# Experts stage of a four-layer kernel: four experts' weights in spent key buffers, ten weight slots instead of fourteen, fills on VectorE

## The chip, the cores and the metric

The kernel runs on one core of a Trainium2 chip as a single launch. The metric is the device time of one execution in microseconds (us). Five engines take part: TensorE (PE), VectorE (DVE), ScalarE (ACT), GpSimd (POOL) and SyncE (SP), each with its own instruction stream that runs strictly in order, with semaphores between them. SP computes nothing: it starts transfers (DMA). An SP instruction that waits on a semaphore holds up every transfer that stands behind it in SP's stream.

## The reference, cut to what matters

Four layers run one after the other on `x` of shape (4, 512, 256): a cross attention with one head, an attention with gated experts, a cross attention with 16 heads over 1601 context rows and a mask, and a mixture of 32 experts. Each has a layer norm ahead of it and a residual sum behind it. The change touches the border between the last two. The last layer is:

```python
logits = x @ gate_weight.T
topw, topi = jax.lax.top_k(softmax(logits), 8)            # 8 of 32 experts for each token
topw = topw / topw.sum(-1, keepdims=True)
pos = (cumsum(oh, axis=0) * oh).sum(-1) - 1               # place of the token at its expert
buf = zeros((32, 256, 256)).at[flat_e, pos].set(flat_x, mode='drop')
gate, up = split(einsum('ech,efh->ecf', buf, gate_up_proj), 2, axis=-1)   # 192 + 192 columns
h = silu(gate) * up
eo = einsum('ecf,ehf->ech', h, down_proj)
tok_out = eo.at[flat_e, pos].get(mode='fill', fill_value=0)
out = (tok_out * flat_w[:, None]).reshape(N, 8, H).sum(1)
```

There are 2048 tokens and 32 experts with room for 256 tokens each, all in float32.

## The kernel before, in words

`attention_c` is the third layer. It walks 16 steps G (four batches of four groups of heads). The keys of one step lie in one of three slots of the tile `kS` (slot G % 3), so slot 1 is last read in step 13, slot 2 in step 14 and slot 0 in step 15. SP waits at the top of step G until the scores of step G-1 are done and then loads the keys of step G+2. The last steps load no keys.

`experts` is the fourth layer, with a part for each engine.

Routing. DVE normalises the last batch (line 135, `normalise`), PE turns it and computes the logits (lines 1979, 1986), DVE picks 8 experts for each token and computes the row of the DRAM table in which each token's copy belongs (`slot`, line 368). POOL then writes the tokens into that table with 32 indirect transfers (line 265), four for each of the 8 choices. A semaphore for each choice (`last[0]` to `last[7]`) tells when its four have landed. POOL zeroes two padding areas ahead of that, at lines 1925 and 1926.

The loop over experts. For expert e, PE does in this order: `turn(e)` is four transposes of the expert's 256 gathered rows (line 1997, from tile `e_buf`), then six gate and up products (line 2021, each recorded as two matmuls), then `turn(e + 1)`, and then `out_of(e - 1)`, the down products of the expert before (line 2007). `out_of` raises the semaphore `d_mm`. ACT copies the turned rows and applies silu (lines 2042, 2046), DVE multiplies (2072, 2073) and scales the result by the routing weight (2064), and POOL adds it into one of two DRAM arrays, `total` or `odd`, with two indirect adding transfers (1938). Each add to one array waits until the one before on the same array has landed. `HALF` says which array: even experts go to `total`, odd ones to `odd`, and the last three, 29 to 31, all to `odd`.

SP's order. SP loads the weights of the first ten experts (lines 1947 and 1948, 320 and 256 KB), then for e = 0, 1, 2, ...: the rows of expert e (`e_buf`, line 1959, 289 KB; the first eight wait for `last[e]`), and right behind it the weights of expert e + 10, into slot (e + 10) % 14 of the tile `e_w`. Weights of an expert i from 14 on wait until `d_mm` is at least i - 13, since that slot must be read out first:

```python
def load_weights(e):
    if e >= NW:
        sp.wait_ge(d_mm, e - NW + 1)
```

When all adds have landed, SP reads both arrays back (1966), DVE sums them (2080), and SP stores the output (1970).

Of the kernel before, what the change touches and what calls it, by code (L numbers as in the profile page):

```python
# [21 lines left out]
P = 128  # L22
# [33 lines left out]

WEIGHT, TOKEN = D, D + ED
ROW = TOKEN + 1
NW = 14
NE = 11  # L60
NO = 11
PRE = 10
FIRST_WEIGHTS = 4
ZFILL = NSLOT // S
TWO_ONES = float(np.array(0x3F803F80, np.uint32).view(np.float32))
# [1240 lines left out]
def attention_c(k, A):  # L1306
# [29 lines left out]
        eng.wait_ge(freed, before + (reads or all_of_it))  # L1336

    with ExitStack() as own:
        kS = k.sb(own, "kS", [P, NS, GH, SK + SK % 2], BF16)
        qS = k.sb(own, "qS", [P, NS, GH, S], BF16)  # L1340
        vaug = k.sb(own, "vaug", [P, 2, NKT, GH, VW])
        mp = k.sb(own, "d_mp", [P, NT, GH, 2])
# [24 lines left out]
        @block.sync  # L1367
        def _(sp):
            def load_x(b):
                if b >= 2:  # L1370
                    sp.wait_ge(n.normed, NT * (b - 1))
                if b >= 1:
                    sp.wait_ge(xb_done, b)
                sp.dma_start(x[:, :, :], k.x_mid[b]).then_inc(ld_x, 16)

            def load_late():
                sp.dma_start(k.boC[:, :], A["C_bo"].partition_broadcast(P)).then_inc(k.loaded_late, 16)
                sp.dma_start(k.woC[:, :, :], A["C_wo"].rearrange("(c p) n -> p c n", p=P)).then_inc(k.loaded_late, 16)
                sp.dma_start(k.wgD[:, :, :], A["D_wg"].rearrange("(c p) n -> p c n", p=P)).then_inc(k.loaded_late, 16)

            def load_k(G):
                b, g = divmod(G, NG)
                row = 0
                for i, w in ((0, 3), (1, 2), (2, 1)):
                    for j in range(w):
                        sp.dma_start(kS[(row + j) * DC:(row + j + 1) * DC, G % NS, :, 0:SK], k.k_parts[b, g, i].rearrange(
                            "(d h) s -> d h s", h=GH)).then_inc(ld_k[G % NS], 16)
                    row += w

            def load_q(G):  # L1390
                b, g = divmod(G, NG)
                if b >= 1:
                    sp.wait_ge(stored[g // 2], 32 * b)
                row = 0
                for w in (3, 2, 1):
                    sp.dma_start(qS[row * DC:(row + w) * DC, G % NS, :, :], k.q_parts[b, g, 0:w].rearrange(
                        "j (d h) s -> (j d) h s", h=GH)).then_inc(ld_q[G % NS], 16)
                    row += w

            def load_v(G):  # L1400
                b, g = divmod(G, NG)
                if G >= 2:
                    sp.wait_ge(v_ready, G - 1)
                else:
                    sp.wait_ge(v_pad, 4)
                cols = slice(GH * DC * g, GH * DC * (g + 1))
                sp.dma_start(vg[:, G % 2, 0:NKT - 1, :], k.v_all[b, :, 0:NKT - 1, cols]).then_inc(ld_v[G % 2], 16)
                sp.dma_start(vg[0:KW[-1], G % 2, NKT - 1, :], k.v_all[b, 0:KW[-1], NKT - 1, cols]).then_inc(ld_v[G % 2], 16)

            def load_maskN(b, t):  # L1410
                if NT * b + t >= 2:
                    sp.wait_ge(biasN, NT * b + t - 1)
                sp.dma_start(rawN[:, t % 2, :], A["mask"][b, t * P:(t + 1) * P]).then_inc(ld_maskN[t % 2], 16)

            def load_maskT(b, j):
                u, (i, w) = NP * b + j, pairs[j]
                if u >= 2:
                    sp.wait_ge(biasT, u - 1)
                rows = KW[i + w - 1]
                sp.dma_start(rawT[0:rows, u % 2, 0:w, :], A["maskT"][b, i * P:i * P + (w - 1) * P + rows].rearrange(  # L1420
                    "(w p) s -> p w s", w=w)).then_inc(ld_maskT[u % 2], 16)

            def store_q(b):
                for m in range(NC):
                    sp.wait_ge(split_q, 4 * (NC * (b - 1) + m + 1))
                    for a in range(2):
                        sp.dma_start(k.q_parts[b, 2 * m + a].rearrange("i p s -> p i s"),
                                     q3[a * GH * DC:(a + 1) * GH * DC, :, m, :]).then_inc(stored[m], 16)

            load_maskN(0, 0)  # L1430
            load_k(0)
            load_q(0)
            load_maskN(0, 1)
            load_late()
            load_x(0)
            load_v(0)
            load_maskT(0, 0)
            load_maskT(0, 1)
            load_maskN(0, 2)
            load_maskN(0, 3)  # L1440
            load_k(1)
            load_q(1)
            for j in range(2, NP):
                load_maskT(0, j)
            load_k(2)
            load_q(2)
            for G in range(NGB):
                b, g = divmod(G, NG)
                if G >= 1:
                    sp.wait_ge(s_mm, GH * NKT * G)  # L1450
                    if G + 2 < NGB:
                        load_k(G + 2)
                        load_q(G + 2)
                if G + 1 < NGB:
                    load_v(G + 1)
                if g == 0 and b + 1 < NB:
                    load_x(b + 1)
                if g == 0 and b >= 1:
                    read_of(sp, ("f", b - 1, 1))
                    r.keep(sp, b - 1)  # L1460
                if g == 1 and b + 1 < NB:
                    load_maskN(b + 1, 0)
                    load_maskN(b + 1, 1)
                    store_q(b + 1)
                if g == 2 and b + 1 < NB:
                    load_maskT(b + 1, 0)
                    load_maskT(b + 1, 1)
                    load_maskN(b + 1, 2)
                    load_maskN(b + 1, 3)
                if g == 3 and b + 1 < NB:  # L1470
                    for j in range(2, NP):
                        load_maskT(b + 1, j)
# [409 lines left out]
def experts(k, A, out):  # L1882
# [8 lines left out]
                                  "copied", "padded", "summed", "warm"))  # L1891
    F2 = FD - P
    ROUTED = 16 * (ZFILL + NB + 2) + 16 * NT * KD * (NB - 1)
    HALF = [1 if e >= ED - 3 else e % 2 for e in range(ED)]
    BEFORE = [HALF[0:e].count(HALF[e]) for e in range(ED)]
    LOGIT, XT = 5, 6
    with ExitStack() as own:
        r = Route(k, own, "r")
        turns = r.xT[:, :, :].rearrange("p c s -> p (c s)").rearrange("p (a c s) -> p a c s", a=2, c=NC)
        w = k.sb(own, "e_w", [P, NW, 2 * NC * FD + 2 * D])  # L1900
        up = w[:, :, 0:2 * NC * FD].rearrange("p i (c n) -> p i c n", c=NC)
        down = w[:, :, 2 * NC * FD:].rearrange("p i (j n) -> p i j n", j=2)
        buf = k.sb(own, "e_buf", [P, NE, 2, ROW])
        bT = k.sb(own, "e_bT", [P, 2, NC, CAP])
        sg = k.sb(own, "e_sg", [P, 2, 2, CAP])
# [12 lines left out]
        def _(g):  # L1918
# [3 lines left out]
            g.tensor_tensor(m.rstd[:, :], m.var[:, :], m.minus_half[:, :], ALU.pow).then_inc(r.n.rstd, 1)  # L1922
            g.wait_ge(k.scattered, ROUTED)
            r.tokens(g)
            g.memset(hT[F2:P, :, 1, :], 0.0).then_inc(padded, 1)
            g.memset(down[F2:P, :, 1, :], 0.0).then_inc(padded, 1)
            g.wait_ge(r.slotted, 1)
            g.wait_ge(r.weight, 1)
            g.wait_ge(r.n.normed, NT)
# [13 lines left out]
        def _(sp):  # L1943
            def load_weights(e):
                if e >= NW:
                    sp.wait_ge(d_mm, e - NW + 1)
                sp.dma_start(w[0:F2, e % NW, :], A["D_w0"][e]).then_inc(ld_w[e % NW], 16)
                sp.dma_start(w[F2:P, e % NW, 0:2 * NC * FD + D], A["D_w1"][e]).then_inc(ld_w[e % NW], 16)

            sp.dma_start(k.total[S * (NB - 1):S * NB].rearrange("(t p) d -> p t d", p=P), k.xl[:, :, :]).then_inc(r.kept, 16)  # L1950
            for e in range(PRE):
                load_weights(e)
            sp.wait_ge(k.scattered, ROUTED)
            for e in range(ED):
# [2 lines left out]
                if e >= NE:  # L1957
                    landed(sp, e - NE)
                sp.dma_start(buf[:, e % NE], k.table[e * CAP:(e + 1) * CAP].rearrange("(p s) d -> p s d", p=P)).then_inc(ld[e % NE], 16)
                if e + PRE < ED:  # L1960
                    load_weights(e + PRE)

            for half, total in enumerate((k.total, k.odd)):
                sp.wait_ge(k.added[half], 32 * HALF.count(half))
# [9 lines left out]
        def _(pe):  # L1974
# [26 lines left out]
            def out_of(e):  # L2001
# [3 lines left out]
                for s in range(2):  # L2005
                    for j in range(2):
                        mm = pe.matmul(ps[:, 6 + e % 2, s * D:(s + 1) * D], hT[:, e % 2, j, s * P:(s + 1) * P],  # L2007
                                       down[:, e % NW, j, :], start=j == 0, stop=j == 1)
                mm.then_inc(d_mm, 1)

            turn(0)
            pe.wait_ge(padded, 2)
            for e in range(ED):
                pe.wait_ge(ld_w[e % NW], 32 * (e // NW + 1))
                pe.wait_ge(bT_ev, e + 1)
                if e >= 2:
                    pe.wait_ge(h_done, 2 * (e - 1))

                for bank, half, cols, done in ((2, 0, 0, None), (2, 1, 2 * P, g_mm), (4, 0, P, u_mm)):
                    for c in range(NC):  # L2020
                        mm = pe.matmul(ps[:, bank + e % 2, half * CAP:(half + 1) * CAP], up[:, e % NW, c, cols:cols + P],  # L2021
                                       bT[:, e % 2, c, :], start=c == 0, stop=c == NC - 1)
                    if done:
                        mm.then_inc(done, 1)
# [25 lines left out]
        def _(v):  # L2050
# [4 lines left out]
            r.shift(v, LOGIT)  # L2055
            r.choose(v)
            r.places(v, LOGIT)

            def read_out(e):
                v.wait_ge(d_mm, e + 1)  # L2060
# [22 lines left out]
class Row(Build):  # L2083
# [74 lines left out]
    def late(self, ctx):  # L2158

        self.xl = self.sb(ctx, "xl", [P, NT, D])  # L2160
        self.woC = self.sb(ctx, "woC", [P, NC, D])
        self.wgD = self.sb(ctx, "wgD", [P, NC, ED])
        self.boC = self.sb(ctx, "boC", [P, D])
# [81 lines left out]
```

## Time and profile before

| | us |
|---|---|
| median of 3 runs | 2313.02 |
| lowest and highest | 2308.89, 2313.45 |
| the profiled execution, its device time | 2306.31 |
| its span, first to last instruction | 2304.5 |

| engine | busy us | share |
|---|---|---|
| PE | 2128.6 | 92% |
| DVE | 1272.5 | 55% |
| ACT | 784.1 | 34% |
| POOL | 624.3 | 27% |

The shares are means over the whole program. The change acts in its last 225 us, and there the rows of single stretches tell more: what PE does without a gap, when SP starts each transfer, and how long it takes to land. In the rows "PEclk" or "clock" is the TensorE clock that was granted, as a share of 2.4 GHz (0.50 is 1.2 GHz). SPq marks the issue of a transfer by SP. "us to landing" is counted from the start of the issue until the data is there.

### The profile page before, as it was taken

The numbers are of one execution on the slowest core, as the hardware profiler recorded it, in microseconds if no ns is written. First come the engines' busy times: TensorE is split into PE (matmuls) and PEld (weight loads), VectorE is DVE, ScalarE is ACT, GpSimd is POOL, SyncE is SP. The second block draws the span as 40 slices with busy tenths as digits, with TensorE's granted clock in tenths as the row PEclk, the third lists the DMA queues.
The fourth block names the chain that finished last, engine by engine and source line by source line (L and its number), as shares of the span: only waits on it lengthen the run. The fifth ranks groups of instructions, "written<-read, shape, count | busy, mean of one in ns | idle before, by whom it ended". The sixth has DMA issues, their size and how long they took to land. (4 is left out here: it accounts for less than half of the span.)

```text
span 2304.5 us, 27811 instructions
## 1 busy us (share of the span) xinstructions
PE 2128.6 (92%) x10471; PEld 1185.2 (51%) x10584; DVE 1272.5 (55%) x2608; ACT 784.1 (34%) x1534; POOL 624.3 (27%) x574
## 2 busy tenths in 40 slices
PE   6999999999999999999869989999999999994994
PEld 3666666756675667656513333333333333323883
DVE  3424664366535664466477677666766766702332
ACT  2412111221122211222105555555655555561220
POOL 4320001300010000000150444128522831505773
PEclk9999999999999999999959999999999999996997
DMA  8861000100010000000183464335434432007995
GB/s 291 215 194 47 1 1 19 65 8 1 1 47 29 1 1 10 1 1 1 29 190 56 128 200 91 73 64 136 99 74 84 114 75 46 24 1 182 237 197 145
DMA packets 105629, 182.92 MB, mean 79 GB/s; under 512 B 38663, under 2 KB 67157, under 8 KB 104728
## 3 DMA queue, kind: packets, MB, share of 16 engines
q1 hardware_dynamic: 87096, 151.15, 26.8%
q0 software_dynamic: 18400, 30.00, 5.3%
q8 instruction: 84, 1.38, 0.3%
q14 instruction: 49, 0.40, 0.1%
HBM read 125.29 MB, written 65.25 MB: 83 GB/s over the span
## 5 line engine op out<-in xcount | busy, mean ns | idle before, releaser
L1781 DVE CUSTOM_DVE_ANT_0 ps<-ps,maskN 128x801 f32<-128x801 f32 (+1 forms) x512 | 502.0, 1011 | 185.4 <-PE ps L1578 177.2
L1754 ACT ACTIVATE d_prob<-ps 128x512 f32<-128x512 f32 (+1 forms) x832 | 471.5, 596 | 380.5 <-PE ps L1602 378.1
L1602 PE MATMUL ps<-qS,kS 99*128 99x512 bf16 (+1 forms) x832 | 317.7, 382 | 7.9 <-issue 4.4
L1578 PE MATMUL ps<-kS,qS 96*128 96x512 bf16 (+2 forms) x1024 | 271.2, 347 | 37.7 <-DMA qS<-q_parts 22.0
L1601 PE MATMUL ps<-maskT,identb 128*128 128x512 bf16 (+1 forms) x751 | 290.5, 387 | 11.2 <-ACT d_prob L1754 11.2
L779 PE MATMUL ps<-oxB,og_or_pT 128*128 128x256 f32 x1024 | 244.9, 383 | 0.0
L796 PE MATMUL ps<-vxB,b_xT 128*128 128x512 f32 x512 | 241.1, 594 | 0.0
L1601 PEld LDWEIGHTS ps<-maskT,identb 128*128 128x128 bf16 (+1 forms) x832 | 81.8, 98 | 282.3 <-ACT d_prob L1754 196.7
L1614 PE MATMUL ps<-d_prob,vaug 128*32 128x512 f32 (+1 forms) x1664 | 224.5, 606 | 0.0
L566 POOL COPY val_or_prob<-val_or_prob 128x64 f32<-128x64 f32 x128 | 30.2, 236 | 655.5 <-DVE val_or_prob L1023 655.5
L779 PEld LDWEIGHTS ps<-oxB,og_or_pT 128*128 128x128 f32 x1024 | 186.1, 190 | 32.1 <-issue 8.3
L1578 PEld LDWEIGHTS ps<-kS,qS 96*128 96x128 bf16 x1024 | 95.6, 99 | 189.6 <-DVE d_mp L1781 47.1
L902 ACT ACTIVATE prob_or_gate<-ps,b_mx 128x512 f32<-128x512 f32 (+3 forms) x128 | 66.4, 525 | 289.8 <-DVE b_mx L1010 289.8
L1019 DVE TENSOR_TENSOR val_or_prob<-ps,b_gm 128x512 f32<-128x512 f32 x128 | 88.5, 692 | 129.3 <-PE ps L796 129.3
L265 POOL DMA_INDIRECT table<-xr,slot x128 | 125.6, 981 | 49.5 <-issue 36.8
L1023 DVE TENSOR_REDUCE val_or_prob<-val_or_prob 128x64 f32<-128x512 f32 x128 | 132.5, 1035 | 4.4
L796 PEld LDWEIGHTS ps<-vxB,b_xT 128*128 128x128 f32 x512 | 93.8, 190 | 77.5 <-issue 66.8
L1088 DVE TENSOR_TENSOR og_or_pT<-b_oT,ps 128x512 f32<-128x512 f32 x128 | 82.2, 684 | 66.9 <-remote 49.3
L1518 POOL TENSOR_SCALAR maskT<-c_rawT 128x1024 bf16<-128x1024 int32 (+1 forms) x28 | 94.8, 3384 | 28.7 <-DMA c_rawT<-in_maskT 14.1
L615 PE MATMUL ps<-og_or_pT,a_ctxN 128*128 128x128 f32 (+1 forms) x832 | 98.7, 277 | 0.0
L615 PEld LDWEIGHTS ps<-og_or_pT,a_ctxN 128*128 128x128 f32 (+1 forms) x832 | 96.7, 194 | 1.5 <-issue 1.5
L585 PE MATMUL ps<-a_ctxT,a_qk 128*128 128x512 f32 (+1 forms) x256 | 93.4, 512 | 0.9 <-PEq L92 0.9
(275 smaller groups left out, 2676.1 us busy)
## 6 DMA issues: line engine op xcount, KB each, us to landing
kS<-k_parts SPq DMA_DIRECT2D x96, 200.1 KB, 7.3
c_rawN<-in_mask SPq DMA_DIRECT2D x16, 800.5 KB, 7.0
c_rawT<-in_maskT SPq DMA_DIRECT2D x24, 512.0 KB
e_w<-in_D_w SPq DMA_DIRECT2D x32, 320.0 KB, 5.0
k_parts<-x_k SPq DMA_DIRECT2D x16, 600.4 KB
table<-xr POOLq DMA_DIRECT2D x16, 578.0 KB
e_buf<-table SPq DMA_DIRECT2D x32, 289.0 KB, 5.3
e_w<-in_D_w SPq DMA_DIRECT2D x32, 256.0 KB, 6.0
```

What stands on the lines that cost most here:

```text
L265: g.indirect_dma_start(out=k.table[:, :], out_offset=bass.IndirectOffsetOnAxis(ap=k.slot[:, j:j + 1], axis=0), in_=k.xr[:, t, :], in_offse ...
L615: mm = pe.matmul(ps[:, 6, m * P:(m + 1) * P], k.ctxNA[0:KW[i], i, m * P:(m + 1) * P], pT[0:KW[i], i, :], start=i == 0 and m == 0, stop=i = ...
L779: mm = pe.matmul(ps[:, 6 + t // 2, (t % 2) * D:(t % 2 + 1) * D], og[:, h % 2, j, t * P:(t + 1) * P], oxB[:, h, j, :], start=first and t % ...
L796: mm = pe.matmul(ps[:, bank, :], xTB[:, c, t * P:(t + 1) * P], vxB[:, c, h, :], start=c == 0, stop=c == NC - 1)
L1023: v.tensor_reduce(val[:, t, h % 2, 0, :], tmp[:, u % 2, :].rearrange("p (e d) -> p d e", e=EB), AX_X, ALU.add).then_inc(val_sum, 1)
L1518: g.tensor_scalar(maskT[0:KW[i], i:i + w, :], rawT[0:KW[i], u % 2, 0:w, :], 0.0, MASKED, ALU.is_equal, ALU.mult).then_inc(biasT, 1)
L1578: mm = pe.matmul(ps[:, 4 + 2 * (m % 2) + a, 0:w], qS[0:KROWS, G % NS, h, t * P:(t + 1) * P], kS[0:KROWS, G % NS, h, at:at + w], start=True ...
L1601: pe.matmul(ps[0:w, h % 2, :], k.identb[0:w, 0:w], maskT[0:w, i, :], start=True, stop=False)
L1602: pe.matmul(ps[0:w, h % 2, :], kS[0:KROWS + 3, G % NS, h, i * P:i * P + w], qS[0:KROWS + 3, G % NS, h, :], start=False, stop=True).then_in ...
L1614: mm = pe.matmul(ps[VW * h:VW * (h + 1), ACC, :], vaug[0:w, G % 2, i, h, :], prob[0:w, T % 2, h, :], start=i == 0, stop=i == NKT - 1)
L1754: nc.scalar.activation(prob[0:w, T % 2, h, :], ps[0:w, h % 2, :], ACT.Exp, scale=SCALE_C).then_inc(exped, 1)
L1781: v.tensor_tensor_reduce(banks, banks, maskN[:, t, MO[half]:MO[half] + w], 1.0, -3.0e38, ALU.add, ALU.max, mp[:, t, h, half:half + 1]).the ...
```

## The change

The tile `kS` now lives until the end of the program, and four experts' weights are laid into its slots 1 and 2 (`k.we`). SP loads experts 0 and 1 in step 14 of `attention_c` and 2 and 3 in step 15. In `experts`, the tile `e_w` shrinks from 14 slots to 10. SP loads experts 4 to 7 ahead of the scatters, and behind the rows of expert e it loads the weights of expert e + 8. The wait in `load_weights` keeps its text, with `NW` now 10. The zero fills move from POOL to DVE, behind the routing, and cover the four new areas as well. `HALF` now alternates to the end, so expert 30 goes to `total`.

```diff
-NW = 14
+NW = 10
-PRE = 10
+PRE = 8
+KEPT = 4
...
+                for e in range(KEPT):
+                    if G == NGB - NG // 2 + e // 2:
+                        sp.dma_start(k.we[e][0:FD - P, :], A["D_w0"][e]).then_inc(k.loaded_late, 16)
+                        sp.dma_start(k.we[e][FD - P:P, 0:2 * NC * FD + D], A["D_w1"][e]).then_inc(k.loaded_late, 16)
...
-    HALF = [1 if e >= ED - 3 else e % 2 for e in range(ED)]
-    BEFORE = [HALF[0:e].count(HALF[e]) for e in range(ED)]
+    HALF = [e % 2 for e in range(ED)]
+    BEFORE = [e // 2 for e in range(ED)]
+    COMING = [min(ED, PRE + e) for e in range(ED + 1)]
...
-            g.memset(hT[F2:P, :, 1, :], 0.0).then_inc(padded, 1)
-            g.memset(down[F2:P, :, 1, :], 0.0).then_inc(padded, 1)
...
-            for e in range(PRE):
+            for e in range(KEPT, COMING[0]):
                 load_weights(e)
...
-                if e + PRE < ED:
-                    load_weights(e + PRE)
+                for i in range(COMING[e], COMING[e + 1]):
+                    load_weights(i)
...
-            pe.wait_ge(padded, 2)
+            pe.wait_ge(padded, 2 + KEPT)
+            pe.wait_ge(k.loaded_late, 16 * (3 + 2 * KEPT))
             for e in range(ED):
-                pe.wait_ge(ld_w[e % NW], 32 * (e // NW + 1))
+                if e >= KEPT:
+                    pe.wait_ge(ld_w[e % NW], 32 * (e // NW + (e % NW >= KEPT)))
...
             r.places(v, LOGIT)
+            v.memset(hT[F2:P, :, 1, :], 0.0).then_inc(padded, 1)
+            v.memset(w[F2:P, :, at + D:], 0.0).then_inc(padded, 1)
+            for e in range(KEPT):
+                v.memset(down(e, 1)[F2:P, :], 0.0).then_inc(padded, 1)
```

SP in the loop over experts, before. The rows of expert 3 (`last3`) to expert 6 (`last6`) with the weights behind each; the first weights that wait are those of expert 14, behind the rows of expert 4. The name `nq_xT_a` is that of an earlier phase's semaphore with the same number; here it is `d_mm`.

```order
L1959 DMA e_buf<-table 128x578 [waits last3]
L1947 DMA e_w<-in_D_w0 64x1280
L1948 DMA e_w<-in_D_w1 64x1024
L1959 DMA e_buf<-table 128x578 [waits last4]
L1947 DMA e_w<-in_D_w0 64x1280 [waits nq_xT_a]
L1948 DMA e_w<-in_D_w1 64x1024
L1959 DMA e_buf<-table 128x578 [waits last5]
L1947 DMA e_w<-in_D_w0 64x1280 [waits nq_xT_a]
L1948 DMA e_w<-in_D_w1 64x1024
L1959 DMA e_buf<-table 128x578 [waits last6]
```

The same place after, from the rows of expert 1 on; `a_ld_vx` is `d_mm` here.

```order
L1973 DMA e_buf<-table 128x578 [waits last1]
L1961 DMA e_w<-in_D_w0 64x1280
L1962 DMA e_w<-in_D_w1 64x1024
L1973 DMA e_buf<-table 128x578 [waits last2]
L1961 DMA e_w<-in_D_w0 64x1280 [waits a_ld_vx]
L1962 DMA e_w<-in_D_w1 64x1024
L1973 DMA e_buf<-table 128x578 [waits last3]
L1961 DMA e_w<-in_D_w0 64x1280 [waits a_ld_vx]
L1962 DMA e_w<-in_D_w1 64x1024
L1973 DMA e_buf<-table 128x578 [waits last4]
```

The first weights that wait for `d_mm` now stand behind the rows of expert 2, not 4, and they are expert 10's.

DVE behind the routing of the last batch, after; `slot` is what POOL's scatters wait for. Before, the row behind `slot` was the first product of the loop (line 2072 there), and the fills stood on POOL ahead of its scatters.

```order
L367 MAX r_nearest<-r_key 128x8 x3
L369 TENSOR_SCALAR slot<-r_nearest 128x32 [waits na_rstd]
L2074 MEMSET e_hT 64x2x256
L2075 MEMSET e_w 64x10x256
L2077 MEMSET kS 64x256 x4
L2092 TENSOR_TENSOR e_hT<-e_sg,ps 128x256 [waits a_s_mm,a_ld_ctx]
```

Six fills now stand between `slot` and the first product of expert 0.

## Rows read from the trace of the kernel before

**Rows 1.** Busy time by stretch: us, each engine's busy time, clock, DMA share, GB/s.

```profile
2128.20:2232.80 104.60, 104.60 (x529) 92.17 (x529) 37.86 (x88) 26.05 (x44) 74.84 (x53) 1.00 1.00 228
```

**Rows 2.** Waits of SP, 2112 to 2215: total us, times, longest.

```profile
SPq L1947 <- PE ps L2007: 40.0, 14, 3.0
```

**Rows 3.** Waits of PE, 2112 to 2272.

```profile
PE ps L1997 <- DMA e_buf<-table: 18.4, 1, 18.4
```

**Rows 4.** Timeline of one turn of the loop: start us, us, engine, line.

```profile
2147.25 0.47 SPq L1947 DMA_DIRECT2D e_w<-in_D_w  x1
...
2148.39 0.61 SPq L1959 DMA_DIRECT2D e_buf<-table  x1
...
2149.64 0.60 PE L1997 MATMUL ps<-ident,e_buf 128*128 128x128 f32 x4
...
2150.08 1.89 PE L2007 MATMUL ps<-e_w,e_hT 128*128 128x256 f32 x8
...
2152.00 0.47 SPq L1947 DMA_DIRECT2D e_w<-in_D_w  x1
...
2154.40 0.60 PE L1997 MATMUL ps<-ident,e_buf 128*128 128x128 f32 x4
```

**Rows 5.** Timeline of SP, weights of expert 10 and rows of expert 1.

```profile
2112.59 0.47 SPq L1947 DMA_DIRECT2D e_w<-in_D_w  x1
...
2114.38 0.34 SPq L1959 DMA_DIRECT2D e_buf<-table  x1
```

**Rows 6.** DMA issues, size, us to landing: issue at 2114.38; at 2139.15; from 2144.4 to 2210.

```profile
e_buf<-table SPq DMA_DIRECT2D x1, 289.0 KB, 4.5
...
e_buf<-table SPq DMA_DIRECT2D x1, 289.0 KB, 2.7
...
e_buf<-table SPq DMA_DIRECT2D x15, 289.0 KB, 5.8
```

**Rows 7.** Timeline of PE, matmuls at full clock and at half.

```profile
2050.66 1.99 PE L1662 MATMUL ps<-woC,d_oT 128*128 128x256 f32 x8
...
2077.07 3.61 PE L1662 MATMUL ps<-woC,d_oT 128*128 128x256 f32 x8 [0.77 <-ACT d_oT L1733]
...
2115.15 1.12 PE L1997 MATMUL ps<-ident,e_buf 128*128 128x128 f32 x4 [18.43 <-DMA e_buf<-table]
```

**Rows 8.** Busy time by stretch as in rows 1, around changes of the clock.

```profile
2074.00:2076.00 2.00, 0.96 (x7) 0.78 (x8) 0.68 (x2) 0.00 (x0) 0.00 (x0) 1.00 0.00 0
2076.00:2078.00 2.00, 1.23 (x5) 0.89 (x4) 0.00 (x0) 0.59 (x1) 0.00 (x0) 0.75 0.00 0
...
1188.00:1190.00 2.00, 1.70 (x5) 0.26 (x4) 2.00 (x5) 0.00 (x0) 0.00 (x0) 0.50 1.03 287
...
2118.00:2120.00 2.00, 2.00 (x6) 1.62 (x5) 0.00 (x0) 0.00 (x0) 1.63 (x2) 0.50 1.06 238
```

**Rows 9.** Timeline of POOL, the larger of its two fills.

```profile
2085.30 3.23 POOL L1926 MEMSET e_w<- 64x3584 f32 x1
```

**Rows 10.** Instructions of line 135 on DVE: ns least, median, most.

```profile
L135 DVE TENSOR_SCALAR xr<-xl,norm_nd_mv,norm_nd_rstd x4: 397/570/3251, 2084.8 to 2088.9; 128x256 f32<-128x256 f32 x4
```

**Rows 11.** Chain that ended last, 2100 to 2130: the fourth scatter.

```profile
2103.63 8.49 DMA table<-xr,slot
```

**Rows 12.** DMA issue at 2111.30, the tenth scatter: us to landing.

```profile
table<-xr,slot POOLq DMA_INDIRECT x1, 3.5
```

**Rows 13.** Chain that ended last, its end: the last adds to odd.

```profile
2269.74 7.59 DMA odd<-e_o,e_buf
...
2280.72 3.72 DMA odd<-e_o,e_buf
...
2287.10 3.82 DMA odd<-e_o,e_buf
```

**Rows 14.** Timeline of SP, reading total back.

```profile
2268.58 1.76 SPq L1966 DMA_DIRECT2D e_sums<-total  x4
```

**Rows 15.** Groups by line on DVE: busy us, mean ns of one.

```profile
L234 DVE MEMSET xr<- 128x1152 f32 x1 | 1.0, 1018 | 1.0 <-PEq L2236 1.0
```

More of the change, by code:

```diff
@@ L1338, in attention_c @@
     with ExitStack() as own:
-        kS = k.sb(own, "kS", [P, NS, GH, SK + SK % 2], BF16)
+        kS = k.kS
         qS = k.sb(own, "qS", [P, NS, GH, S], BF16)
@@ L1900, in experts, with up, down @@
         w = k.sb(own, "e_w", [P, NW, 2 * NC * FD + 2 * D])
-        up = w[:, :, 0:2 * NC * FD].rearrange("p i (c n) -> p i c n", c=NC)
-        down = w[:, :, 2 * NC * FD:].rearrange("p i (j n) -> p i j n", j=2)
+        at = 2 * NC * FD
+        def up(e):
+            own_w = k.we[e][:, 0:at] if e < KEPT else w[:, e % NW, 0:at]
+            return own_w.rearrange("p (c n) -> p c n", c=NC)
+        def down(e, j):
+            own_w = k.we[e] if e < KEPT else w[:, e % NW]
+            return own_w[:, at + j * D:at + (j + 1) * D]
         buf = k.sb(own, "e_buf", [P, NE, 2, ROW])
@@ L1947, in load_weights @@
                 sp.dma_start(w[0:F2, e % NW, :], A["D_w0"][e]).then_inc(ld_w[e % NW], 16)
-                sp.dma_start(w[F2:P, e % NW, 0:2 * NC * FD + D], A["D_w1"][e]).then_inc(ld_w[e % NW], 16)
+                sp.dma_start(w[F2:P, e % NW, 0:at + D], A["D_w1"][e]).then_inc(ld_w[e % NW], 16)
             sp.dma_start(k.total[S * (NB - 1):S * NB].rearrange("(t p) d -> p t d", p=P), k.xl[:, :, :]).then_inc(r.kept, 16)
-            for e in range(PRE):
+            for e in range(KEPT, COMING[0]):
                 load_weights(e)
@@ L2007, in out_of @@
                         mm = pe.matmul(ps[:, 6 + e % 2, s * D:(s + 1) * D], hT[:, e % 2, j, s * P:(s + 1) * P],
-                                       down[:, e % NW, j, :], start=j == 0, stop=j == 1)
+                                       down(e, j), start=j == 0, stop=j == 1)
                 mm.then_inc(d_mm, 1)
             turn(0)
-            pe.wait_ge(padded, 2)
+            pe.wait_ge(padded, 2 + KEPT)
+            pe.wait_ge(k.loaded_late, 16 * (3 + 2 * KEPT))
             for e in range(ED):
-                pe.wait_ge(ld_w[e % NW], 32 * (e // NW + 1))
+                if e >= KEPT:
+                    pe.wait_ge(ld_w[e % NW], 32 * (e // NW + (e % NW >= KEPT)))
                 pe.wait_ge(bT_ev, e + 1)
@@ L2020, in _ @@
                     for c in range(NC):
-                        mm = pe.matmul(ps[:, bank + e % 2, half * CAP:(half + 1) * CAP], up[:, e % NW, c, cols:cols + P],
+                        mm = pe.matmul(ps[:, bank + e % 2, half * CAP:(half + 1) * CAP], up(e)[:, c, cols:cols + P],
                                        bT[:, e % 2, c, :], start=c == 0, stop=c == NC - 1)
@@ L2160, in late @@
         self.xl = self.sb(ctx, "xl", [P, NT, D])
+        self.kS = self.sb(ctx, "kS", [P, NS, GH, SK + SK % 2], BF16)
+        spare = [self.kS[:, 1 + e // 2].rearrange("p h s -> p (h s)").bitcast(F32) for e in range(KEPT)]
+        n = 2 * NC * FD + 2 * D
+        self.we = [m[:, e % 2 * n:(e % 2 + 1) * n] for e, m in enumerate(spare)]
         self.woC = self.sb(ctx, "woC", [P, NC, D])
```

## The prediction

> **What bounds the kernel now.** I read the last 225 us stage by stage, and first the busy time by stretch. From 2128.2 to 2232.8 PE is busy for all of 104.6 us at full clock [rows 1]. The reader should see that nothing else matters there: a turn of the loop takes 2154.40 - 2149.64 = 4.76 us, from one `turn` to the next [rows 4], and PE works through all of it. Then the waits. PE waits for `e_buf` only once, for the first expert [rows 3]. SP, by contrast, waits 14 times for line 2007, that is for `d_mm` [rows 2]. So SP's transfers are already paced by PE, at a distance that PE does not feel. Last comes the timeline of a turn, which gives that distance. At 2147.25 `d_mm` releases a weight load, and the rows of the next expert are issued 1.14 us behind it, at 2148.39 [rows 4]. The weights are those of expert 18, so `d_mm` had to be 5, and the rows are expert 9's. Their `turn` comes two whole turns after the one at 2149.64.
>
> **The change part by part.** The distance first, since it decides. `load_weights(i)` waits for `d_mm` of at least i - NW + 1. Before, the weights behind the rows of expert e are expert e + 10's, so the wait is for e + 10 - 13 = e - 3. After, they are expert e + 8's and the wait is for e + 8 - 9 = e - 1. The rows of expert e + 1 stand behind those weights in SP's stream. Before, they are issued once `out_of(e - 4)` has ended. After, only once `out_of(e - 2)` has. PE's order from there is the six products of expert e, then `turn(e + 1)`, which needs those very rows. Two turns, 9.5 us, of lead are gone. What is left is the time from a release of SP to the next `turn`: 2154.40 - 2152.00 = 2.40 us [rows 4].
>
> The tightened wait is thus at the head of a queue: behind it stand both weight transfers and the rows of the next expert, and PE waits for the rows. The weights themselves have over six turns to land and cost nothing.
>
> How long do the rows take from the release? Call it W. In the loop of before, the rows land 5.8 us after their issue (median of 15), which makes W 1.14 + 5.8 = 6.94 [rows 4, 6]. There each load runs into the one before it. The nearest row for a load that does not is the first pair: weights issued at 2112.59, rows at 2114.38, landing 4.5 us later [rows 5, 6], so W = 2114.38 + 4.5 - 2112.59 = 6.29, with POOL's transfers beside it as they will be after. The far bound below is the shortest landing of rows with no weights just ahead, 2.7, giving W = 1.14 + 2.7 = 3.84 [rows 6]. I take 6.29, since it has the same two transfers ahead of the same third. Every one of these is above 2.40, so PE must wait.
>
> From the landing the round closes like this: `turn(e + 1)`, then `out_of(e - 1)`, whose end raises `d_mm` and releases SP again. That is 2152.00 - 2149.64 = 2.36 us at full clock [rows 4]. A turn of the loop then takes W + 2.36 = 8.65 us, in place of 4.76. The products of expert e lie inside W and are hidden.
>
> The clock is the second unknown. PE would work 4.76 us of each 8.65 and wait for the rest. When PE's work thinned out at 2074 to 2076 (0.96 busy of 2.00), the clock fell within the next 2 us [rows 8], and at 2118 to 2120 it still stood at half although PE was then busy without a gap [rows 8]. At half clock eight matmuls of the down product's shape took 3.61 us against 1.99, and a `turn` 1.12 against 0.60 [rows 4, 7]. That adds 1.62 + 0.52 = 2.14 to the round: 10.79 us. Half clock in the products costs nothing, as W covers them. I take two thirds of the 2.14, since the drop follows a gap of this size but a turn whose products run slowly leaves a shorter gap to the next. So 8.65 + 1.43 = 10.08 us.
>
> How many turns? The coupling binds from the weights of expert 10 (behind the rows of expert 2) to those of expert 31 (behind the rows of expert 23), so it holds back the rows of experts 3 to 24: 22 turns. From expert 25 on no weights stand between, all rows start at once, and PE is back at 4.76. The loss is 22 x (10.08 - 4.76) = 117.0 us; between 22 x 3.89 = 85.6 at full clock and 22 x 6.03 = 132.7 at half. With W at 6.94 and half clock it would be 147.0, with W at 3.84 and full clock 31.7.
>
> The start. The fill on POOL took 3.23 us [rows 9] and one of the four normalisations on DVE took 3.251 us against a median of 0.570 [rows 10], while it ran. Without that fill the routing, and so `slot` and the scatters, come 2.7 us sooner. The fourth scatter took 8.49 us to land, behind ten experts' weights, where the tenth took 3.5 [rows 11, 12]. With four experts' weights in that queue I expect up to 5 us of that back. What is late next is POOL's own pace of four scatters for each choice, so not all of it reaches the third `turn`. I take 6 us, with bounds of 2.7 and 7.5.
>
> The fills now stand on DVE behind `slot`: 512 + 2560 + 4 x 256 = 4096 elements per lane, at 1018 ns for 1152 [rows 15] some 3.6 us. PE needs them only at expert 0's products, which wait for the scatters to land and for the rows after them. That cover exceeds 3.6 us. If it were gone, it would be 3.6 us once. The same row that shows a POOL fill holding up DVE raises the reverse, that DVE's fills hold up POOL's first scatters: 0 to 3.6 us. I take 0. The Trainium skill (SBUF — State Buffer, "Who interferes with whom") says a VectorE instruction with at most one SBUF input, outside the two-port modes, leaves GpSimd alone, and warns that two-port ones stop it from writing descriptors. By that the fills cost 0, and the sum stands; no row before shows a DVE fill beside a scatter.
>
> The early loads. Eight transfers go into slots that are spent, issued in the last two steps of the attention, behind everything else in SP's stream, so no one waits behind them. PE's new wait for them ends long before expert 0. I cost them at nothing.
>
> The end. Three adds to `odd` follow one another at the end of before; their last transfers take 7.59, 3.72 and 3.82 us, and the second lands at 2280.72 + 3.72, which is 7.1 us after the first at 2269.74 + 7.59 [rows 13]. With 30 on `total`, one such round goes. What is late next is that `total` is read back only after expert 30's add, not at 2268.58 [rows 14], and that this reading slows the last add as it slowed the first here (7.59 against 3.72). I take 6 us, bounds 0 and 9.
>
> **The sum.** -6 - 6 + 117.0 = +105 us. Against the profiled execution's 2306.31 that is 2411.3. The median of the runs shown is 6.71 higher, which would give 2418.0. I take the middle, so a base of 2309.7, and forecast **2415 us**.
>
> **The rivals.** All on that base, with the 12 us of gains taken off.
>
> Full clock throughout: the gaps are too short for the clock to fall. For it: at 2074 to 2076 PE idled for half of the stretch and the clock was still granted in full [rows 8]. Time: 2309.7 - 12 + 85.6 = 2383.
>
> Half clock in every round: each wait puts the next round at 1.2 GHz. For it: at 1188 to 1190 PE was busy 1.70 of 2.00 and still stood at 0.50 [rows 8]. Time: 2309.7 - 12 + 132.7 = 2430. The Trainium skill (TensorE: Matmul & The Clock Gate, "HAM oscillation — how this bites in real kernels") tells of a loop that waits for a transfer in each tile and starts every tile at the slow clock. By that rule this case would be the likeliest.
>
> The loads land much faster once they no longer run into each other. Time at the far bound: 2309.7 - 12 + 31.7 = 2329.
>
> On the other side, faster: the rows land before PE asks. Place: `turn` of experts 3 to 24. The 12 us of gains win if the loss is under 12 / 22 = 0.55 us a turn, that is if W stays below 4.76 + 0.55 - 2.36 = 2.95 us, of which 1.14 is issue. That leaves 1.8 us for a landing whose shortest row is 2.7, and with 576 KB ahead of it 4.5 [rows 6]. Time without any wait: 2298. That the memory is freed but the distance stays, so that nothing changes at all, would need the wait to be written otherwise than it is.
>
> **How the numbers follow.** The forecast 0.52, full clock 0.18, half clock 0.20, fast landing 0.06, faster 0.04 (of which about a quarter within the bound of no change). A measurement of this kernel cannot tell less than 0.2%, some 4.6 us, from no change. So faster 0.03, same 0.01, slower 0.96. The range reaches from below the full clock case to above the half clock case, with W some tenths shorter or longer: 2370 to 2445.
>
> **What would show it.** In the profile after, PE's waits at `turn` for `e_buf` appear about 22 times and sum to 70 to 110 us, where there was one. The turns of experts 3 to 24 take 8.6 to 10.8 us and those from 25 on 4.76. SP waits for the down products at nearly every weight load. The granted clock between lies below 1.00. The normalisation on DVE shows no instruction of 3 us, the first scatter starts some 2.7 us sooner, and only one add to `odd` follows expert 29's. The prediction is wrong if PE shows no wait for `e_buf` in the middle of the loop, or if that wait is there and the turns are shorter than 8 us. The clock is wrong if it stays at 1.00 or lies at 0.50 throughout.

## The result and the profile after

The change made the kernel slower: a median of 2396.49 us (8 runs) against 2310.49 us (8 runs of the kernel before), ratio 1.0372 with a 95% interval of 1.0358 to 1.0386. That is 86 us more. The forecast was 2415, within 2370 to 2445.

The waits of the kernel after answer to [rows 2, 3]. First PE's, then SP's, from 2050 us to the end: engine and line, what was waited for, us in total, times, longest.

```profile
PE ps L2011 <- DMA e_buf<-table: 82.0, 24, 12.1
```

```profile
SPq L1961 <- PE ps L2021: 163.4, 22, 8.8
```

In this kernel line 2011 is `turn`, 2021 is `out_of`, 2037 the gate and up products, 1961 and 1962 the weights and 1973 the rows. PE waits for an expert's rows 24 times instead of once, and SP waits for the down products at 22 weight loads instead of 14. The longest of PE's waits is the first expert's. The others sum to 82.0 - 12.1 = 69.9 us, and the 22 of them that lie in the next stretch to 203.16 - 134.76 = 68.4.

The stretch from `turn(2)` to `turn(24)`, 22 turns, answers to [rows 1]; the second row is one of these turns. Columns as there.

```profile
2121.51:2324.67 203.16, 134.76 (x529) 108.02 (x529) 37.85 (x88) 26.02 (x44) 82.68 (x59) 0.87 0.60 125
2177.93:2186.04 8.11, 4.97 (x25) 4.11 (x25) 1.72 (x4) 1.18 (x2) 3.09 (x2) 1.00 0.68 141
```

22 turns took 203.16 us, 9.23 each, where 22 x 4.76 = 104.6 would have done. PE did the same work and was busy for 134.76 of it, at a mean clock of 0.87. The timeline of PE over two turns answers to [rows 4].

```profile
2168.53 0.66 PE L2011 MATMUL ps<-ident,e_buf 128*128 128x128 f32 x4 [3.28 <-DMA e_buf<-table]
2169.02 3.21 PE L2021 MATMUL ps<-e_w,e_hT 128*128 128x256 f32 x8
2172.02 3.17 PE L2037 MATMUL ps<-e_bT,e_w 128*128 128x256 f32 x12
2177.93 0.66 PE L2011 MATMUL ps<-ident,e_buf 128*128 128x128 f32 x4 [2.74 <-DMA e_buf<-table]
2178.42 1.89 PE L2021 MATMUL ps<-e_w,e_hT 128*128 128x256 f32 x8
2180.15 2.75 PE L2037 MATMUL ps<-e_bT,e_w 128*128 128x256 f32 x12
2186.04 0.73 PE L2011 MATMUL ps<-ident,e_buf 128*128 128x128 f32 x4 [3.14 <-DMA e_buf<-table]
```

The reader sees both kinds of turn. From 2168.53 the down products take 3.21 us, at half clock for the most part, and the turn is 9.40 us long. From 2177.93 they take 1.89, and it is 8.11 us long. The full 22 hold 7 turns with 1.89 and 15 with 3.05 to 3.58. SP's side of the same turn, and the landing of the rows issued from 2150 to 2250, answer to [rows 5, 6].

```profile
2172.26 0.47 SPq L1961 DMA_DIRECT2D e_w<-in_D_w  x1
2172.76 0.60 SPq L1962 DMA_DIRECT2D e_w<-in_D_w  x1
2173.41 0.59 SPq L1973 DMA_DIRECT2D e_buf<-table  x1
2180.34 0.47 SPq L1961 DMA_DIRECT2D e_w<-in_D_w  x1
```

```profile
e_buf<-table SPq DMA_DIRECT2D x11, 289.0 KB, 4.5
```

The release at 2172.26 leads to rows that are issued 1.15 us later and land 4.5 us after that (the median of 11), 5.65 us in all. Their `turn` starts at 2177.93, and 2.41 us behind that start, at 2180.34, SP is released again. Over all 22 turns, the timelines of SP and PE give 5.80 us in the mean from a release to the `turn` (5.44 to 6.48) and 3.43 from the `turn` to the next release: 2.41 or 2.42 in the 7 turns with 1.89, 3.57 to 4.11 in the other 15. The two sum to the 9.23.

The start of the stage, from the timeline of the kernel after, answers to [rows 9, 10]: the normalisation, then the fills on DVE beside POOL's first scatters.

```profile
2088.02 1.38 DVE L136 TENSOR_SCALAR xr<-xl,norm_nd_mv,norm_nd_rstd 128x256 f32<-128x256 f32 x4 [2.69 <-POOL norm_nd_rstd L1938]
...
2099.89 1.12 POOL L266 DMA_INDIRECT table<-xr,slot  x1 [11.86 <-DVE slot L369]
2100.17 2.19 DVE L2075 MEMSET e_w<- 64x2560 f32 x1 [0.48 <-issue]
2101.31 0.97 POOL L266 DMA_INDIRECT table<-xr,slot  x1 [0.30 <-issue]
2102.36 0.82 DVE L2077 MEMSET kS<- 64x256 f32 x3
2102.59 0.98 POOL L266 DMA_INDIRECT table<-xr,slot  x1 [0.31 <-issue]
```

All four normalisations take 1.38 us together. The scatters beside the fills take 0.97 and 0.98 us and start 1.28 us apart. The rows of expert 0 are issued once the first four scatters have landed. First the kernel before, the first scatter and these rows, then the rows here:

```profile
2099.65 1.12 POOL L265 DMA_INDIRECT table<-xr,slot  x1 [11.13 <-DVE slot L368]
...
2112.19 0.35 SPq L1959 DMA_DIRECT2D e_buf<-table  x1
```

```profile
2106.03 0.35 SPq L1973 DMA_DIRECT2D e_buf<-table  x1
```

That is 12.54 us before and 2106.03 - 2099.89 = 6.14 us here, 6.4 less. The end of the chain that ended last answers to [rows 13].

```profile
2372.62 8.59 DMA odd<-e_o,e_buf
2382.54 6.13 DMA e_sums<-odd
```

Put together, stage by stage. The stage's first transfer starts at 2086.14 here and at 2082.88 in the profile before, 3.3 us later. No edit explains that: this offset is there before any edited instruction runs (the last product of line 779, which is line 780 here, starts at 1141.0 before and at 1144.3 here), and over the profiles of this study the start lies anywhere from 2081.7 to 2087.2. From there to `turn(2)` it is 35.4 us against 43.0, 7.6 less: the scatters start 3.0 us sooner and take 6.4 us less to land, and of these 9.4 us 1.8 go again, 1.5 of them in PE's wait for the rows of expert 2. The 22 turns took 98.5 us more. From the last product to the end it is 28.3 against 32.3, 4.0 less. 3.3 - 7.6 + 98.5 - 4.0 = 90.2, the difference of the two spans (2394.7 and 2304.5).

### The profile page after: what moved, and what is told of

It is laid out like the page before. It is cut to its first block and busy times, and to the rows that moved or that the text cites. A ratio compares the mean times of both kernels' runs of the same rounds, so it can differ in the third digit from the quotient of the medians.

```text
span 2394.7 us, 27814 instructions
## 1 busy us (share of the span) xinstructions
PE 2162.1 (90%) x10471; PEld 1202.6 (50%) x10584; DVE 1272.9 (53%) x2614; ACT 783.4 (33%) x1534; POOL 620.7 (26%) x572
## 3 DMA queue, kind: packets, MB, share of 16 engines
q8 instruction: 84, 1.38, 0.2%
## 5 line engine op out<-in xcount | busy, mean ns | idle before, releaser
L2084 DVE TENSOR_SCALAR e_o<-ps,e_buf 128x256 f32<-128x256 f32 x64 | 28.0, 480 | 135.6 <-PE ps L2021 135.6
```

## The experiments

Theory: the lead of two turns that the rows of the next expert lost, because they stand behind a weight load that now waits for a product two turns later. Rivals: that the ten slots or the weights in the key buffers cost it in themselves; that the loss is proportional to the lead; and, for its size, that the clock has no part in it or that the place in the queue has none. Each ratio is to the kernel before as it ran beside the kernel in question; its median was 2308.91 us for the first four kernels below and 2310.30 for the last three.

**One number: how far ahead the weights are loaded.** Everything of the change stays but this, once with 6 and once with 7:

```diff
-PRE = 8
+PRE = 6
```

> The changed kernel with the weights of expert e + 6 behind the rows of expert e, so that the wait is for e - 3 again, as before the change; ten slots, early loads, fills and totals stay as changed. Lead theory: two turns (9.5 us) of lead return, PE waits for the rows of at most the first experts, the turns are 4.76 us, and only the gains at both ends are left: 2310.5 - 12 = about 2299 us (2294 to 2304). Rival, the smaller set of slots or the weights that lie in the key buffers cost the time themselves: 2350 us or more. Rival, too few weights ahead: PE waits at the weights of some experts, 2310 to 2330.

Measured: 2299.82 us, ratio to the kernel before 0.9962 (0.9948 to 0.9976). The waits of PE:

```profile
PE ps L2011 <- DMA e_buf<-table: 14.7, 3, 13.0
```

Of these the first expert's is 13.0, and two more sum to 1.7. The loss is gone with one number, and the time is 9 us below the kernel before, 0.4%. The 22 turns take 107.10 us here (from 2122.00 to 2229.10), against 104.6 before. So ten slots, weights in the key buffers and two experts' weights ahead of the scatters cost no more than these 2.5 us, of which the two waits are 1.7.

> As the first, with expert e + 7 behind the rows of expert e: the wait is for e - 2, one turn of lead less than before the change, 2.40 + 4.76 = 7.16 us from release to the turn. Rows in the loop of before land 6.3 to 8.2 us after the release. Lead theory: a small wait in some turns, 0 to 0.6 us each, 2300 to 2313, expected 2305. Rival, the loss is proportional to the lead that is gone: half of it remains, about 2350.

Measured: 2299.81 us, 0.9958 (0.9943 to 0.9973).

```profile
PE ps L2011 <- DMA e_buf<-table: 14.9, 6, 12.3
```

Five waits beside the first, 2.6 us in all. The time is just below my range. With one turn of the lead given back the loss is gone as well, so it is not proportional to the lead: 7.16 us are enough for nearly every turn, 2.40 for none, and no lead between them was tried. The rows that were issued from 2150 to 2215 landed 5.3 us after the issue in the median, which with the 1.15 of the issues ahead is 6.45 us, within the 7.16. The number 6 keeps a turn more in reserve and takes no longer.

**The clock.** The waits of the changed kernel stay, but PE has something to do in them. The results of the added products are not used:

```diff
                     if done:
                         mm.then_inc(done, 1)
+                if 2 <= e <= 23:
+                    for i in range(6):
+                        pe.matmul(ps[:, (e + 1) % 2, 0:CAP], up(e)[:, i % NC, 0:P], bT[:, e % 2, i % NC, :],
+                                  start=True, stop=True)
                 if e + 1 < ED:
                     turn(e + 1)
```

> The changed kernel with six more products in each of the turns 2 to 23, between the products of an expert and the next turn, into a bank that the turn overwrites, their results unused: PE has 2.6 us more of work where it waited some 3 us. Theory that the clock adds to the wait: the clock stays at 1.00, a turn takes about 5.8 from release to turn plus 2.36, 8.2 us instead of 9.24, so 22 x 1.0 = 23 us less: about 2374 (2368 to 2380). Rival, the length of a turn is the landing alone: no change, 2396; or the added products run past the landing and cost up to 22 x 0.5 = 11 us.

Measured: 2371.72 us, 1.0279 (1.0258 to 1.0300). The 22 turns by stretch, columns as above, and PE's waits:

```profile
2116.37:2297.98 181.61, 166.44 (x792) 140.58 (x792) 37.99 (x89) 26.02 (x44) 83.33 (x60) 1.00 0.66 140
```

```profile
PE ps L2011 <- DMA e_buf<-table: 28.7, 24, 12.7
```

PE computed more and the kernel was 25 us faster by the medians, 21 by the ratios. The clock stood at 1.00 through the stretch, and a turn took 181.61 / 22 = 8.25 us instead of 9.23. From a release to the `turn` it was 5.84 us in the mean, as in the changed kernel (5.80); from the `turn` to the next release it was 2.41 or 2.42 in every turn, instead of 3.43 in the mean. So about 1.0 us of each turn, 22 us in all, is what the waits cost through the clock, beside the waiting itself.

**The place in the queue.** The wait is as late as in the changed kernel, but it stands ahead of the rows, and the weights follow behind them:

```diff
-PRE = 8
+PRE = 7
...
                 if e >= NE:
                     landed(sp, e - NE)
+                if 3 <= e <= 24:
+                    sp.wait_ge(d_mm, e - 2)
                 sp.dma_start(buf[:, e % NE], k.table[e * CAP:(e + 1) * CAP].rearrange("(p s) d -> p s d", p=P)).then_inc(ld[e % NE], 16)
```

> The changed kernel with the same wait for the same turn, but the rows ahead of the weights behind it: rows of expert e wait for d_mm of e - 2, the weights of expert e + 7 follow. The release comes as late as in the changed kernel; only the 576 KB are no longer in front. Queue theory: the rows land 3 to 4 us after the release instead of 5.8, a turn takes 5.6 to 6.4 us, 2318 to 2335 us, expected 2325. Rival, the wait alone costs it and the place in the queue does not matter: 2385 or more.

Measured: 2325.35 us, 1.0081 (1.0062 to 1.0100). The landing of the rows issued from 2150 to 2250, and PE's waits:

```profile
e_buf<-table SPq DMA_DIRECT2D x17, 289.0 KB, 3.3
```

```profile
PE ps L2013 <- DMA e_buf<-table: 34.8, 24, 12.4
```

The rows land 3.3 us after the release instead of 5.65: 1.15 us less for the issues ahead and 1.2 less for the 576 KB in front. A turn takes 6.05 us (from 2118.71 to 2251.85 for 22), 3.2 less than in the changed kernel. In the means, 2.3 of these lie between release and `turn` (3.51 us instead of 5.80) and 0.9 between `turn` and release (2.54 instead of 3.43); the clock is at 0.99 in the mean again. So some 71 of the 86 us, 67 by the ratios, need both, the late release and the weights in front. The late release by itself still costs 16 us against the kernel before (19 by the ratio), and 25 against the two kernels with the lead.

**The three parts of the gain,** each undone by itself in the kernel with the number 6. First the early loads, which here stand at the start of the experts stage:

```diff
+            for e in range(KEPT):
+                sp.dma_start(k.we[e][0:FD - P, :], A["D_w0"][e]).then_inc(k.loaded_late, 16)
+                sp.dma_start(k.we[e][FD - P:P, 0:2 * NC * FD + D], A["D_w1"][e]).then_inc(k.loaded_late, 16)
             for e in range(KEPT, COMING[0]):
                 load_weights(e)
```

(and are gone from `attention_c`).

> The kernel with e + 6, but the first four experts' weights are loaded at the start of the experts stage, into the same key buffers, instead of in the attention's last two steps. Six experts' weights are then ahead of the scatters in SP's stream, as against two with the early loads and ten before the change. Theory that the early loads shorten the landing of the first scatters: some 3 to 4 us back, 2303 (2300 to 2306). Rival, POOL's pace of the scatters hides it: 2300, no change.

Measured: 2300.49 us, 0.9962 (0.9948 to 0.9977), the same. From the stage's first transfer to `turn(2)` it is 35.2 us here, and 35.3 with the early loads. My expectation missed: from the first scatter to the rows of expert 0 it is 6.44 us with six experts' weights in front, 6.12 with two, and 6.14 with the four of the changed kernel. So the relief does not need the four loads during the attention. The kernel before, with ten in front, is the only one with 12.54 us; that the number ten is the reason is argued from this, as no kernel with the other parts of the change had ten.

Then the fills, back on POOL ahead of the scatters:

```diff
+            g.memset(hT[F2:P, :, 1, :], 0.0).then_inc(padded, 1)
+            g.memset(w[F2:P, :, at + D:], 0.0).then_inc(padded, 1)
+            for e in range(KEPT):
+                g.memset(down(e, 1)[F2:P, :], 0.0).then_inc(padded, 1)
             g.wait_ge(r.slotted, 1)
...
             r.places(v, LOGIT)
-            v.memset(hT[F2:P, :, 1, :], 0.0).then_inc(padded, 1)
-            v.memset(w[F2:P, :, at + D:], 0.0).then_inc(padded, 1)
-            for e in range(KEPT):
-                v.memset(down(e, 1)[F2:P, :], 0.0).then_inc(padded, 1)
```

> The kernel with e + 6, with all fills back on POOL ahead of its scatters. Theory that a fill on POOL holds up one normalisation on DVE: an instruction of about 3 us there again, the scatters 2.7 to 3.7 us later, about 2303 (2301 to 2305). Rival, fills beside the scatters cost the same on DVE: no change, 2300.

Measured: 2304.56 us, 0.9977 (0.9965 to 0.9989). The normalisation on DVE, ns least, median and most:

```profile
L136 DVE TENSOR_SCALAR xr<-xl,norm_nd_mv,norm_nd_rstd x4: 477/609/2398, 2089.1 to 2092.4; 128x256 f32<-128x256 f32 x4
```

The long instruction is back, at 2398 ns somewhat shorter than the 3 us expected. The scatters start 2.15 us later, counted from the stage's first transfer, and `turn(2)` comes after 37.4 us instead of 35.3. The times alone don't part it from the kernel with 6, as the intervals overlap. The row does. From the first scatter to the rows of expert 0 it is 6.38 us, so the fills have no part in that landing.

Last the totals, with the last three experts on `odd`:

```diff
-    HALF = [e % 2 for e in range(ED)]
-    BEFORE = [e // 2 for e in range(ED)]
+    HALF = [1 if e >= ED - 3 else e % 2 for e in range(ED)]
+    BEFORE = [HALF[0:e].count(HALF[e]) for e in range(ED)]
```

> The kernel with e + 6, with the last three experts' adds all to odd as before the change. Theory that one round of adding goes with alternating totals: 4 us back (that is what the tail behind the last product lost in the changed kernel's profile), 2304 (2302 to 2307). Rival, the reading back of total then collides instead and takes the gain: 2300.

Measured: 2306.79 us, 0.9984 (0.9975 to 0.9993). The end of the chain that ended last:

```profile
2275.17 8.40 DMA odd<-e_o,e_buf
2286.97 3.83 DMA odd<-e_o,e_buf
2293.46 3.74 DMA odd<-e_o,e_buf
2298.54 6.38 DMA e_sums<-odd
```

Three adds to `odd` follow one another again, as in [rows 13]. The profile is of this kernel's slowest execution, 2312.91 us. From the last product to the end it is 39.8 us in it, where the profiles of the kernels with 6 and alternating totals have 28.7 to 31.5. The medians differ by 7 us, the ratios to the runs before by 0.22%, some 5 us.

## Why the prediction was right, and where its terms were off

The mechanism was the one forecast. The release for d_mm of e - 1 instead of e - 3, the rows behind it, and PE waiting for them in 22 turns: the waits and the two kernels with the lead given back show each of these. The turns from expert 25 on took 4.76 us, as said. The rivals "faster" and "fast landing" are out. The time by itself does not decide on the clock, since 2396.49 lies nearer to the full clock case (2383) than to the forecast (2415); the 0.87 in the mean, with 7 turns at full clock and 15 slower ones, puts both pure cases out. Two of the signs were met only nearly: the 22 waits sum to 68.4 us, where 70 to 110 was said, and single turns took 7.92 to 10.37 us, where 8.6 to 10.8 was said.

Three terms were mis-sized, and the forecast lay 19 us above the median.

- The time from release to `turn`, W. Taken at 6.29, it was 5.80 in the mean, which made a turn 0.5 us too long, 11 us in all. The landing itself was read well, 4.5 us. But the 1.79 us that I counted from the weights to the rows of that pair [rows 5] is more than the issues take, as the second part of the weights shows:

```profile
2113.09 0.60 SPq L1948 DMA_DIRECT2D e_w<-in_D_w  x1
```

It is issued by 2113.69, and the rows start at 2114.38. In between SP waits for the scatters of the second choice: from 2112 to 2120 it waits for the table twice, 4.0 us in all, 3.3 the longer. That wait of 0.7 us does not come back in the loop, where the same two issues take the 1.14 us of [rows 4]. With 1.14 + 4.5 the estimate would have been 5.64.

- The clock. I took two thirds of 2.14 us, 1.43; the changed kernel and the one with the added products give 1.0 to 1.1 a turn, some 8 us less in all. With the 11 of W that is the gap between the 117.0 us of the forecast and the 98.5 measured. Of the two factors the share held, as 15 of 22 turns were slow. That was luck more than insight: the reason that I gave for it, a shorter gap behind a slow turn, was not tested, and the waits ahead of the 7 fast turns (1.50 to 3.19 us) overlap with those ahead of the slow ones (2.88 to 3.71). The price did not hold: a slow turn lost 1.5 us, not 2.14. `turn` itself took 0.66 to 0.81 us, not the 1.12 of a stretch at half clock throughout [rows 7], and the down products 3.05 to 3.58, not 3.61.

The Trainium skill (TensorE: Matmul & The Clock Gate, "HAM oscillation — how this bites in real kernels") tells of a loop whose every tile starts slow after waits for a transfer that it puts at about 3 to 5 us. The trace agrees in part: here, with waits of 1.50 to 3.71 us, 15 of 22 turns were slow.

- The two ends, whose misses cancel. The start gave 7.6 us, where I took 6 with 7.5 as the upper bound. The normalisations fell from 3.251 us at most [rows 10] to 1.38 for all four, and the scatters start 13.75 us after the stage's first transfer (2099.89 - 2086.14), where before it was 16.77 (2099.65 - 2082.88): 3.0 us, where I took 2.7. Their landing gave 6.4, where I took up to 5. The fills on DVE were hidden, since PE's first product of expert 0 starts only at 2110.93. The Trainium skill (SBUF — State Buffer, "Who interferes with whom") has such fills leave GpSimd alone. The trace agrees: the scatters beside them took 0.97 and 0.98 us, as elsewhere. The end gave 4.0 us where I took 6. What I had named as late next fits the difference: total's read-back, issued at 2372.74, now meets the last add to `odd`, which took 8.59 us instead of 3.82. In the kernel before and in the one with the last three experts on `odd`, too, the add beside the read-back was the long one (7.59 and 8.40 us).

The early loads, which I cost at nothing, cost nothing that can be told in the time. But the relief of the scatters' queue, which I laid to the four loads that are left in it, is there with six as well.

What stays open: which turns the clock slows, and which part of W is the transfers' own time and which POOL's adds beside them. No kernel without the adds was run.

## What to carry to other kernels

When a ring of buffers is made smaller, count the wait, not only the memory: the release of a load moves later by as many turns as the ring has lost more than the distance of the prefetch (here four slots against two turns, so two turns), and everything behind that load in the issuing engine's stream moves with it. Here a ring of ten with a prefetch of eight took 86 us more than the kernel before, and the same ring with a prefetch of six or seven 9 us less, by what the other parts of the change give at the two ends. And a short transfer that is needed next should not stand behind a long one that is needed later: with the same late release, the rows ahead of the weights took 71 us less.

## What the runs showed that I had not expected

Six products a turn whose results nobody reads made the kernel 25 us faster (21 by the ratios), since they kept the granted clock at 1.00 where the waits had let it fall to 0.87 in the mean. And the two forms of the lead, 7.16 and 11.9 us, could not be told apart in time (2299.81 and 2299.82 us), although rows in the loop of before took up to 7.0 us to land after an issue 1.14 us behind the release.
